# End of the cross-attention and start of the feed-forward: output projection placed inside the last period, normalisation by quarters on VectorE, gate and up weights loaded ahead

## What was changed

Twelve of the sixteen pieces of the last output projection move into slots 2 to 5, 10 to 13 and 22 to 25 of the last period, accumulating in the four halves of the two PSUM tensors that the row maxima used; only the piece of the last group stays behind the period. GpSimd sums the last period's keys only up to step 4, and TensorE takes the steps 5 to 7 straight from the exponentials. VectorE reads denominators and context from PSUM and makes reciprocal and product by quarters of 128 columns, where ScalarE copied both, VectorE inverted in thirds and GpSimd multiplied. The layer norm's factors are made tile by tile. The residual is written into x_sb in place of a buffer y. The gate weights are loaded into the memory of ctxT and the up weights into a buffer that self-attention uses for prod and cx and cross-attention for xT; both loads are issued within the cross-attention, behind the last loads of queries, and the cross-attention's block ends when they have landed. Only the down weights are still loaded in the feed-forward block.

```diff
--- before.py
+++ after.py
...
-        prod = sb("prod", [P, B, D])
+        prod = up_later[:, 0]
...
-        cx = sb("cx", [P, B, D])
+        cx = up_later[:, 1]
...
+    if i == GROUPS - 1:
+        for t in range(NT):
+            for piece, s in enumerate((2 + t, 10 + t, 22 + t)):
+                at[s].append((("out", b, t), piece))
...
-        xT = sb("xT", [P, KT, S])
-        y = sb("y", [P, NT, D])
+        xT = up_later[:, 0]
...
+        LAST_SUMMED = 5
...
-                return (ps_job[:], ps_mx[0][:, 0:S])[job[2] % 2]
+                return ps_mx[job[2] // 2][:, job[2] % 2 * S:(job[2] % 2 + 1) * S]
...
+            sp.wait_ge(job_done, JOB["V", B - 1, 1] + 1)
+            sp.dma_start(gate_weights(ctxT).rearrange("p (c n) -> p c n", n=W_CHUNK),
+                         w_quantized[:, :, 0, :].rearrange("c p n -> p c n")).then_inc(w_ffn_in[0], 16)
+            sp.wait_ge(job_done, JOB["Q", GROUPS - 1] + 1)
+            sp.dma_start(up_weights(up_later).rearrange("p (c n) -> p c n", n=W_CHUNK),
+                         w_quantized[:, :, 1, :].rearrange("c p n -> p c n")).then_inc(w_ffn_in[1], 16)
+            for m in range(2):
+                sp.wait_ge(w_ffn_in[m], 16)
...
+            def spread_last(t):
+                pool.wait_ge(moments_ready, NT * (B - 1) + t + 1)
+                if t == 0:
+                    pool.wait_ge(x_ready, NT * (B - 1))
+                c, before = slice(t, t + 1), 4 * (B - 1) + 4 * t
+                nc.gpsimd.tensor_tensor(var[:, c], moments[:, t, 1:2], eps[:, c], ALU.add).then_inc(rstd_step, 1)
+                pool.wait_ge(rstd_step, before + 1)
+                nc.gpsimd.tensor_tensor(rstd[:, c], var[:, c], minus_half[:, c], ALU.pow).then_inc(rstd_step, 1)
+                pool.wait_ge(rstd_step, before + 2)
+                nc.gpsimd.tensor_tensor(shift[:, c], moments[:, t, 0:1], rstd[:, c], ALU.mult).then_inc(rstd_step, 1)
+                pool.wait_ge(rstd_step, before + 3)
+                nc.gpsimd.tensor_tensor(shift[:, c], shift[:, c], minus_one[:, c], ALU.mult).then_inc(rstd_step, 1)
...
-                for kt in range(1, KVT - 1):
+                for kt in range(1, KVT - 1 if i < GROUPS - 1 else LAST_SUMMED):
...
-            normalise(GROUPS - 1)
-            spread(B - 1)
+            for t in range(NT):
+                spread_last(t)
...
-                act.wait_ge(rstd_step, 4 * (b + 1))
-                nc.scalar.activation(x_sb[:, t * B + b, :], y[:, t, :], ACT.Identity, bias=shift[:, t:t + 1],
+                act.wait_ge(rstd_step, 4 * (b + 1) if b < B - 1 else 4 * (b + t + 1))
+                nc.scalar.activation(x_sb[:, t * B + b, :], x_sb[:, t * B + b, :], ACT.Identity, bias=shift[:, t:t + 1],
...
-            take_context(GROUPS - 1)
-            evict(("den", GROUPS - 1))
...
-                        pe.wait_ge(summed, ADDS * (of + 1))
+                        pe.wait_ge(summed, ADDS * (of + 1) if of < GROUPS - 1 else ADDS * of + 2 * (LAST_SUMMED - 1))
                         for j in range(HPG):
                             i = nc.tensor.matmul(to[DH * j:DH * j + DH, :], ones[:], acc[:, j, :], start=True, stop=False)
                     else:
                         pe.wait_ge(exp_done, SLOTS * (of + 1))
-                        for j in range(HPG):
-                            i = nc.tensor.matmul(to[DH * j:DH * j + DH, :], ones[:], exp_tile(SLOTS * (of + 1) - HPG + j),
-                                                 start=False, stop=True)
+                        for kt in range(KVT - 1 if of < GROUPS - 1 else LAST_SUMMED, KVT):
+                            for j in range(HPG):
+                                i = nc.tensor.matmul(to[DH * j:DH * j + DH, :], ones[:], exp_tile(SLOTS * of + HPG * kt + j),
+                                                     start=False, stop=kt == KVT - 1)
                 elif kind == "out":
                     _, b, t = job
-                    if piece == 0:
-                        pe.wait_ge(normalised, G * (b + 1))
+                    if b < B - 1:
+                        if piece == 0:
+                            pe.wait_ge(normalised, G * (b + 1))
+                    else:
+                        if piece == 0:
+                            pe.wait_ge(mx_taken, UNITS * GROUPS)
+                        pe.wait_ge(normalised, G * b + piece + 1 + (t if piece == G - 1 else 0))
...
-            for job in LAST:
-                for piece in range(PIECES[job[0]]):
-                    work(job, piece)
+            for piece in range(PIECES["den"]):
+                work(("den", GROUPS - 1), piece)
+            for t in range(NT):
+                work(("out", B - 1, t), G - 1)
...
-                nc.vector.tensor_tensor(y[:, t, :], bank(job), x_sb[:, t * B + b, :], ALU.add).then_inc(job_split, 1)
+                y = x_sb[:, t * B + b, :]
+                nc.vector.tensor_tensor(y, bank(job), y, ALU.add).then_inc(job_split, 1)
                 dve.wait_ge(job_split, SPLIT[job] + 1)
-                nc.vector.bn_stats(stats[:, t, :], y[:, t, :]).then_inc(stats_ready, 1)
+                nc.vector.bn_stats(stats[:, t, :], y).then_inc(stats_ready, 1)
...
-            for piece in range(3):
-                invert(GROUPS - 1, piece)
+            dve.wait_ge(job_done, JOB["den", GROUPS - 1] + 1)
+            dve.wait_ge(pv_done, KVT * GROUPS)
+            dve.wait_ge(normalised, GROUPS - 1)
+            for t in range(NT):
+                cut = slice(t * P, (t + 1) * P)
+                nc.vector.reciprocal(rden[:, cut], ps_job[:, cut]).then_inc(inverted, 1)
+                dve.wait_ge(inverted, 3 * (GROUPS - 1) + t + 1)
+                nc.vector.tensor_tensor(context(GROUPS - 1)[:, cut], ps_pv[:, cut], rden[:, cut], ALU.mult).then_inc(normalised, 1)
...
+def gate_weights(tile):
+    return tile[:].rearrange("p k s -> p (k s)").bitcast(BF16)
+
+
+def up_weights(tile):
+    return tile[:].rearrange("p h k s -> p (h k s)").bitcast(BF16)
...
-        w_sb = [sb(name, [P, D * I // P], BF16) for name in ("w_gate", "w_up", "w_down")]
-        w_gate, w_up = (w_sb[m][:].rearrange("p (k n) -> p k n", k=KT) for m in range(2))
-        w_down = w_sb[2][:].rearrange("p (m n) -> p m n", m=MI)
+        w_gate, w_up = (w.rearrange("p (k n) -> p k n", k=KT) for w in (gate_weights(gate_later), up_weights(up_later)))
+        w_down_sb = sb("w_down", [P, D * I // P], BF16)
+        w_down = w_down_sb[:].rearrange("p (m n) -> p m n", m=MI)
...
-            for m in range(3):
-                sp.dma_start(w_sb[m][:].rearrange("p (c n) -> p c n", n=W_CHUNK),
-                             w_quantized[:, :, m, :].rearrange("c p n -> p c n")).then_inc(w_in[m], 16)
+            sp.dma_start(w_down_sb[:].rearrange("p (c n) -> p c n", n=W_CHUNK),
+                         w_quantized[:, :, 2, :].rearrange("c p n -> p c n")).then_inc(w_down_in, 16)
...
-                        pe.wait_ge(w_in[0], 16)
+                        pe.wait_ge(w_ffn_in[0], 16)
...
-                        pe.wait_ge(w_in[1], 16)
+                        pe.wait_ge(w_ffn_in[1], 16)
...
+        ctxT = ctx.enter_context(nc.sbuf_tensor("ctxT", [P, KT, S2], F32))
+        up_later = ctx.enter_context(nc.sbuf_tensor("up_later", [P, 2, KT, S], F32))
+        w_ffn_in = [ctx.enter_context(nc.semaphore(f"w_{name}_in")) for name in ("gate", "up")]
```

More of the change, by code:

```diff
@@ L42, with self_attention @@
 MASKED = -2.0 ** 100
-def self_attention(nc, A, x_sb, ahead, staged, w_mean, w_quantized):
+def self_attention(nc, A, x_sb, ahead, staged, w_mean, w_quantized, up_later):
     with ExitStack() as ctx:
@@ L498, in cross_period, with cross_attention @@
     return at
-def cross_attention(nc, A, x_sb, ahead, staged):
+def cross_attention(nc, A, x_sb, ahead, staged, up_later, w_quantized, w_ffn_in):
     with ExitStack() as ctx:
@@ L596, in before_in_bank @@
             if job[0] == "out" and job[1] == B - 1:
-                return names[n - 2] if job[2] > 1 else names[n - 1] if job[2] == 0 else None
+                return None
             return names[n - 1]
@@ L947, in residual @@
                 dve.wait_ge(job_done, JOB[job] + 1)
-                if b and t == 0:
-                    dve.wait_ge(x_ready, NT * b)
-                nc.vector.tensor_tensor(y[:, t, :], bank(job), x_sb[:, t * B + b, :], ALU.add).then_inc(job_split, 1)
+                y = x_sb[:, t * B + b, :]
+                nc.vector.tensor_tensor(y, bank(job), y, ALU.add).then_inc(job_split, 1)
                 dve.wait_ge(job_split, SPLIT[job] + 1)
-                nc.vector.bn_stats(stats[:, t, :], y[:, t, :]).then_inc(stats_ready, 1)
+                nc.vector.bn_stats(stats[:, t, :], y).then_inc(stats_ready, 1)
                 dve.wait_ge(stats_ready, NT * b + t + 1)
@@ L978, in _, with feed_forward @@
                             low(job)
-            for piece in range(3):
-                invert(GROUPS - 1, piece)
+            dve.wait_ge(job_done, JOB["den", GROUPS - 1] + 1)
```

(24 more changed lines are left out.)

## The computation

```python
x = _layernorm(x + _L0_attn_ref(x, ...))
x = _layernorm(x + _L0_xattn_ref(x, ctx_2048, ctx_2048, mask, Wq, Wk, Wv, Wo))
x = _layernorm(x + _L0_ffn_ref(x, w_gate, w_up, w_down))

# _L0_xattn_ref
scores = jnp.einsum('bqghd,bkgd->bghqk', Q / math.sqrt(dh), K) + m * rel   # then masked
w = jax.nn.softmax(scores, axis=-1)
out = jnp.einsum('bghqk,bkgd->bqghd', w, V)
return out.reshape(b, q_len, G * Hpg * dh) @ Wo

# _L0_ffn_ref: activations to 8 bits per token, weights ternary
gate = bitlinear(x, w_gate)
up = bitlinear(x, w_up)
return h_bitlinear(jax.nn.silu(gate) * up, w_down)
```

## Baseline

| | |
|---|---|
| time, median of 3 runs | 1417.66 us (1413.38 to 1418.14) |
| the profiled execution: time, span | 1418.76 us, 1417.0 us |
| busy share over the span: TensorE, VectorE, ScalarE, GpSimd | 85%, 61%, 44%, 49% |
| TensorE's granted clock: 985 to 995 us, 995 to 1005 us | 1.00, 0.55 |
| 1020 to 1030 us, 1030 to 1040 us, 1040 to 1050 us, 1050 to 1060 us | 1.00, 0.68, 0.50, 0.63 |
| TensorE busy in 1000 to 1020 us, 1030 to 1050 us | 9.96 us, 3.16 us |
| last period: first scores, last exponential ends | 962.75 us, 996.34 us |
| one of the two groups of denominator matmuls (4 heads), clock low | 1.94 us |
| one step of the values (4 heads), clock full | 1.06 us |
| GpSimd's last sum ends | 1004.35 us |

### Its profile

One profiled execution on the slowest core, in us unless ns is written; L12 is line 12 of the kernel. 1 busy time (PEld: TensorE's weight loads), 2 busy tenths in 40 slices (PEclk: granted clock), 3 DMA queues, 4 the chain that ended last, 5 costly groups with the idle time before them and its releaser, 6 DMA issues. The chain is left out here.

```text
span 1417.0 us, 15096 instructions
## 1 busy us (share of the span) xinstructions
PE 1207.2 (85%) x5410; PEld 598.2 (42%) x5410; DVE 858.4 (61%) x1070; ACT 624.1 (44%) x1050; POOL 695.3 (49%) x383
## 2 busy tenths in 40 slices
PE   5988897757889999999999999998546888888875
PEld 2433343324534454444444454442213554554553
DVE  0768587862756556765566656661127767776762
ACT  0243233221355555465545545465023556555544
POOL 1010011100368688776667887778305556555652
PEclk8999898977899999999999999999668999999997
DMA  9465153404120113011030111000050000000000
GB/s 327 133 271 171 67 193 98 153 22 120 36 92 24 46 35 94 18 28 38 21 93 23 46 35 34 5 20 1 0 182 0 9 16 8 16 16 15 8 15 23
DMA packets 43736, 90.53 MB, mean 64 GB/s; under 512 B 6328, under 2 KB 22588, under 8 KB 43088
## 3 DMA queue, kind: packets, MB, share of 16 engines
q1 hardware_dynamic: 33904, 53.88, 13.0%
q0 software_dynamic: 6048, 32.25, 6.2%
q10 hardware_dynamic: 3712, 3.48, 0.7%
HBM read 59.15 MB, written 12.47 MB: 51 GB/s over the span
## 5 line engine op out<-in xcount | busy, mean ns | idle before, releaser
L936 DVE TENSOR_REDUCE c_mx<-c_ps_mx 128x1 f32<-128x1024 f32 x256 | 305.3, 1213 | 175.9 <-PE c_ps_mx L857 174.3
L762 ACT ACTIVATE c_probs<-c_ps_s 128x512 f32<-128x512 f32 x512 | 294.8, 599 | 258.4 <-PE c_ps_s L868 241.2
L711 POOL TENSOR_TENSOR c_acc<-c_acc,c_probs 128x1024 f32<-128x1024 f32 x160 | 375.2, 2383 | 9.6 <-ACT c_probs L762 9.0
L868 PE MATMUL c_ps_s<-c_q,c_k 128*128 128x512 f32 x512 | 272.3, 553 | 26.9 <-ACT c_probs L762 17.7
L278 PE MATMUL a_ps_qkv<-a_w_qkv,a_xT 128*128 128x512 f32 x384 | 177.7, 624 | 16.1 <-DMA a_xT<-in_xT_t 8.1
L868 PEld LDWEIGHTS c_ps_s<-c_q,c_k 128*128 128x128 f32 x512 | 94.2, 190 | 201.7 <-ACT c_probs L762 136.2
L857 PE MATMUL c_ps_mx<-c_k,c_q 101*128 101x512 f32 x512 | 168.2, 410 | 11.0 <-DMA c_q<-c_q_lo 9.4
L711 POOL TENSOR_TENSOR c_acc<-c_probs 128x1024 f32<-128x1024 f32 x32 | 75.4, 2379 | 203.1 <-PE c_ps_job L835 144.7
L881 PE MATMUL c_ps_pv<-c_probs,c_v 128*32 128x512 f32 x1024 | 138.4, 613 | 1.8 <-ACT c_probs L762 1.8
L278 PEld LDWEIGHTS a_ps_qkv<-a_w_qkv,a_xT 128*128 128x128 f32 x384 | 76.8, 202 | 113.1 <-issue 95.3
L857 PEld LDWEIGHTS c_ps_mx<-c_k,c_q 101*128 101x128 f32 x512 | 96.6, 194 | 49.6 <-issue 17.8
(11 more groups left out here) (155 smaller groups left out, 1734.8 us busy)
## 6 DMA issues: line engine op xcount, KB each, us to landing
a_w_raw<-in_w_ffn POOLq DMA_DIRECT2D x32, 768.0 KB, 6.2
ctxT<-in_ctxT SPq DMA_DIRECT2D x4, 2048.0 KB, 9.4
c_q<-c_q_hi SPq DMA_DIRECT2D x128, 64.0 KB
w_quantized<-a_w_ints POOLq DMA_DIRECT2D x18, 384.0 KB, 2.8
c_k<-c_k_hi SPq DMA_DIRECT2D x32, 128.0 KB
c_q<-c_q_lo SPq DMA_DIRECT2D x64, 64.0 KB
out<-f_res SPq DMA_DIRECT2D x16, 256.0 KB, 2.0
a_w_qkv<-in_w_qkv SPq DMA_DIRECT2D x3, 1024.0 KB, 11.6
```

The costliest lines, as they stand in the source:

```text
L711: nc.gpsimd.tensor_tensor(to, old, pair_tile(n), ALU.add).then_inc(summed, 1)
L762: nc.scalar.activation(exp_tile(n), ps_s[n % 2][:], ACT.Exp).then_inc(exp_done, 1)
L868: nc.tensor.matmul(ps_s[n % 2][:], k[:, g, kt * P:(kt + 1) * P], q[:, g, j, :], start=True, stop=True).then_inc(s_done, 1)
L936: nc.vector.tensor_reduce(out=mx[:, i % 2, m:m + 1], in_=ps_mx[m % 2][:], axis=AX.X, op=ALU.max).then_inc(mx_taken, 1)
```

## Timing with the edit

New time over old: 0.9856, so faster.

| | before | after |
|---|---|---|
| median of 4 runs each | 1416.36 us | 1395.29 us (1394.69 to 1396.24) |
| ratio | | 0.9856, 95% interval 0.9841 to 0.9870 |
| span of the profiled execution | 1417.0 us | 1394.4 us |

The account below looks back on a forecast made before the run. A serial chain from the last exponential through denominators, normalisation, projection and norm to the up-weight wait was taken as the bound. Savings of 14.8 + 2.2 + 10 = 27 us gave 1391 us, range 1384 to 1401.

Parts of the forecast that it names:

- The prefetch: Start of the feed-forward: early loads remove the up-weight wait, first up matmuls start 10 us earlier; loads lie beside small transfers.
- The part behind the denominators: Denominators to last norm of the cross-attention: 29.1 us become 14.3 us, by the forecast's sum 14.8 us removed.
- four quarters of reciprocal and product: Behind the last denominators: reciprocal 0.85 us and product about 0.2 us per quarter, 4.4 us for all four.
- The chain that makes the layer norm's factors on GpSimd: End of the cross-attention: four tile-wise chains, about 1.9 us each, taken as the new limit, 7.6 us.
- the rest: After the quarters: first residual and statistics 1.6 us, four factor chains 7.6 us, one norm 0.73 us.
- The last period: Last cross-attention period: about 10 us of TensorE work follow GpSimd's product, so the last exponential ends some 4 us later.
- The way from the last exponential to the denominators: End of the last period: values and four denominator groups at full clock take about 5.5 us, where 11.9 us passed.
- its own strongest way to the other side: Loads of about 14 us hold up queries' small transfers, stall a period; late pieces at low clock: 1425 us; slower 0.03.
- The sum: Whole kernel: 14.8 us behind the denominators, net 2.2 us up to them, 10 us from the prefetch: 27 us gained.

## Afterwards

### Why the prediction of 1391 us was right in sign and place, and 4 us too fast

The main cause of the gain of 21 us is the serial chain at the end of the cross-attention. From the first scores of the last period to the last norm it went from 74.53 to 53.70 us, 20.8 us less. With the whole end made serial again (all sixteen projection pieces behind the period and behind GpSimd's product) the same stretch took 63.8 us: so about 10.1 us come from overlapping the projection with the last period and the normalisation (8.4 us by the medians of the two kernels), and 10.7 us from the shorter sums of GpSimd, the layer norm's factors by tiles, and a clock that fell less. The prefetch, which hides 9.9 us of waiting, adds only 3.1 us net: with the loads put back into the feed-forward the kernel took 1398.17 us against 1395.29 us.

- **The part behind the denominators**, forecast at 14.3 us where 29.1 us were, took 13.3 us. The four quarters of reciprocal and product came 1.19 us apart and took 4.84 us up to the first residual (forecast 4.4, where four times 0.85 + 0.2 us make 4.2). The chain that makes the layer norm's factors on GpSimd was taken for the limit at 1.9 us per tile, and was not: its longest step, a power, takes 0.55 us for one column where four columns took 1.02 us, so the tiles follow at VectorE's 1.52 us, and the rest took 8.46 us (forecast 9.9).
- **The last period**, forecast 4 us longer for the twelve moved pieces, is 4.27 us longer by the run that only takes them out again (31.58 against 35.85 us). The path was right too: GpSimd's product ended 25.75 us behind the period's first scores with the pieces inside and 25.74 us without, and from there to the last exponential it took 10.1 us (forecast 10 us of TensorE's work). Against the kernel before it is just 2.26 us, because in that trace the clock had fallen at the denominators of period 14 (1.94 us for a group of four heads, 1.06 us in every other trace here). That the moved pieces keep the clock up is not shown: with them taken out, the clock stayed at 1.00 there too.
- **The way from the last exponential to the denominators**, forecast at 5.5 us, took 4.55 us, at full clock. GpSimd's short sums alone are not the 7.25 us that this stretch lost: with the long ones put back it grew by 2.5 us only. Before the change GpSimd's last sum ended 8.0 us behind the last exponential, and with the long sums put back 3.8 us behind it: the moved pieces delay the exponentials and not GpSimd, so they use up part of the same wait.
- **The prefetch is the step that failed.** The prediction took 10 us for it, and 9.86 us were hidden. But it booked nothing against them, with the words that the loads lie beside small transfers, although its own strongest way to the other side named just that. The step is this term put at nothing. The two loads (4 MB) were issued 1.3 to 2.5 us ahead of two transfers of 8 KB; these landed after 6.0 us where 1.9 us were usual, TensorE idled 4.75 us, its clock fell to 0.50 for the next 5 us, and period 15 began 6.65 us late. The price was less than feared (a whole stall of 14 us and late pieces at the low clock), and not nothing. With the loads held back until the two transfers had landed, period 14's start and length were those of the kernel before to the hundredth, and the kernel took 1388.27 us.
- **The sum**: forecast 14.8 + 2.2 + 10 = 27 us; the stages give 15.8 + 5.0 + 9.9 - 6.65 = 24.0 us. The missing term of 6.65 us is larger than the miss, since the chain gave 3.8 us more than forecast (20.8 against 17.0), and 2.0 us of that are the clock that fell in the traced execution of the kernel before. That the two errors go against each other is luck: the time lies 4.3 us above 1391 us. Counted from the median of four runs the gain is 21.1 us where 27 were forecast; of these 5.9 us the stages hold 3.0, the rest of the kernel 1.4, and 1.5 lie between the traces and the medians.

The Trainium skill, "DMA: Bandwidth & Descriptors", section "Queues, rings and completion order", says that each DMA engine goes round its queue rows packet by packet. The traces agree in kind: the small transfers, on another queue, landed 5.5 and 6.5 us after their issue, at 936.4 us at the latest and so before either load had landed (936.6 and 942.5 us). They were not served behind all of the loads, but three times as late as alone; why that much is not shown.

Of the 10.7 us that are there without any overlap, most can be read from the traces of the kernel before and of the one with the whole end made serial. The clock at the denominators of period 14 gave 2.0 us. The tile-wise factors gave 2.6 us (from the last statistics to the last norm 2.3 us instead of 4.9 us). The sixteen pieces took 15.4 us instead of 17.0 us at the same work, 1.6 us for a clock that rose sooner. The last 4.6 us lie between the last exponential and the denominators, where TensorE's wait of 6.16 us for GpSimd's sums is gone and eight more matmuls have come. How much of these 4.6 us is the clock, which rose within the matmuls there, stays open.

### What to carry to other kernels

A prefetch is not free because its engine is idle and its data is needed late: ask what small, urgent transfer is issued right behind it, and hold the big load back with one wait until that has landed. Here this turned a prefetch worth 3 us into one worth 10 us (1398.17 us without it, 1395.29 us with it, 1388.27 us with it held back). And parts of an overlap are not worth what the whole is: undone alone, the place of the pieces, the quarters and the short sums cost 1.9, 3.1 and 2.5 us by the stages (0.3, 2.0 and 2.2 us by the medians), while the first two together, with all sixteen pieces waiting for the product, cost 10.1 us (8.4). The likely reason is that each hides what the other exposes; how much of it is the added wait of the twelve pieces was not measured.

### What the runs showed of the hardware

- 4 MB moved beside the scores, maxima and sums of a period, 339 GB/s over ten microseconds, slowed none of them: the period took 31.79 us with and without.
- A wait of TensorE of the same length can leave the clock alone or not. After 1.61 us of waiting at the same place the pieces ran on at 1.12 and 1.02 us in the changed kernel, and after 1.62 us at 1.84 and 1.83 us in the one with the loads held back, which cost 1.7 us. (With the loads in the feed-forward, with the product on GpSimd, and with GpSimd's long sums the wait was 1.62 us as well, and the piece behind it took 1.13, 1.12 and 1.12 us.) The clock's fall ahead of the denominators of period 14 is of the same kind. First the kernel before, then the one with the pieces behind the period. Each waits for ScalarE twice at the same place (0.48 us the second time), but the values behind it take 1.32 us in the one and 1.06 us in the other, and the denominators 1.94 and 1.06 us:

```profile
966.56 0.49 PE L868 MATMUL c_ps_s<-c_q,c_k 128*128 128x512 f32 x1 [1.25 <-ACT c_probs L762]
...
967.97 1.32 PE L881 MATMUL c_ps_pv<-c_probs,c_v 128*32 128x512 f32 x8
...
970.56 1.94 PE L831 MATMUL c_ps_job<-c_acc,c_ones 128*32 128x512 f32 x8 [0.55 <-POOL c_acc L711]
```

```profile
972.15 0.50 PE L893 MATMUL c_ps_s<-c_q,c_k 128*128 128x512 f32 x1 [1.28 <-ACT c_probs L783]
...
973.56 1.06 PE L906 MATMUL c_ps_pv<-c_probs,c_v 128*32 128x512 f32 x8
...
976.16 1.06 PE L850 MATMUL c_ps_job<-c_acc,c_ones 128*32 128x512 f32 x8 [1.11 <-POOL c_acc L732]
```

  The Trainium skill, "TensorE: Matmul & The Clock Gate", Part 1, says that the clock has the two levels 1.2 and 2.4 GHz and that the moment of the change varies between runs of one kernel. By that rule a fall of the clock in one of two traces need not come from an edit. Both levels stand in the traces: the changed kernel's TensorE was granted 0.50 from 937 to 942 us, and the kernel before 1.00 in the same stretch. How the moment varies between executions of one kernel no run here shows, as each kernel has one trace. The two falls named here were worth 1.7 and 2.0 us.
- GpSimd's power, on 128 rows, took 1.02 us for four columns and 0.55 us for one.
